# A transformer layer on one core: value halves in contiguous blocks, first loads reordered, the last items of self-attention written out, sign weights read back later

## What was changed

The values are laid out so that each block of 128 rows is contiguous: VectorE's transpose writes `(j s)` instead of `(s j)`, and the casts write `v` as four blocks of 128, from which a matmul takes its weights. `pT` and `v` exist twice, by the parity of the item. The first loads are issued in another order: ScalarE's queue has only W_K and W_Q, SyncE's has x tiles 0 to 3, W_V, x tiles 4 to 7, W_O, and after the first k projection the other eight x tiles; VectorE's first weight transposes move between the x tiles. The last head's four items are written out on every engine: the last k, q, v projections and scores come ahead of the value products of that head, which go into two banks in turn, and norm statistics and their application move among them. The signs of the gate and up weights are read back at the first head of the third batch of cross-attention instead of at its beginning.

```diff
-        pT = [sb(f"pT_{p}", [P, E, PCOLS], F32R) for p in ("hi", "lo")]
-        v = [sb(f"v_{p}", [P, E, VCOLS], F32R) for p in ("hi", "lo")]
+        pT = [[sb(f"pT{i}_{p}", [P, E, PCOLS], F32R) for p in ("hi", "lo")] for i in range(2)]
+        v = [[sb(f"v{i}_{p}", [P, NT, E, R], F32R) for p in ("hi", "lo")] for i in range(2)]
...
+        FIRST = ITEMS - B
+        Z_BANK = (z_bank, k_bank, z_bank, k_bank)
...
+        placed_probs = placed[:, :, 0:PCOLS]
+        placed_values = placed[:, :, PCOLS:SLAB].rearrange("p a (j s) -> p j a s", j=NT)
...
@@ SyncE
-                for t in range(B * NT):
+                def load_x(t):
                     sp.dma_start(acc[:, t, :], x_v[:, t, :]).then_inc(x_loaded[t], 16)
+
+                for t in range(NT):
+                    load_x(t)
+                load_projection(sp, "wv", wv, 0)
+                for t in range(NT, 2 * NT):
+                    load_x(t)
+                load_output(sp, 0)
+                sp.wait_ge(k_full, 1)
+                for t in range(2 * NT, B * NT):
+                    load_x(t)
...
+                loads(H - 1, 0, False)
+                exchange(FIRST + 2, 0)
+                loads(H - 1, 2, False)
+                keep_signs(H - 1, 0)
+                exchange(FIRST + 3, 1)
+                for m in (1, 2):
+                    keep_signs(H - 1, m)
@@ GpSimd
-                    nc.gpsimd.tensor_tensor(v[1][:], placed[:, :, PCOLS:SLAB], v[0][:].bitcast(F32), ALU.subtract).then_inc(v_lo, 1)
+                    nc.gpsimd.tensor_tensor(v[par][1][:], placed_values, v[par][0][:].bitcast(F32), ALU.subtract).then_inc(v_lo, 1)
                     pool.wait_ge(pv_hi, i * 2 + 2)
-                    nc.gpsimd.tensor_tensor(pT[1][:], placed[:, :, 0:PCOLS], pT[0][:].bitcast(F32), ALU.subtract).then_inc(p_lo, 1)
+                    nc.gpsimd.tensor_tensor(pT[par][1][:], placed_probs, pT[par][0][:].bitcast(F32), ALU.subtract).then_inc(p_lo, 1)
@@ TensorE
+                def values_product(i, b, bank):
...
-                            last_mm = nc.tensor.matmul(z_bank[:, j * P:S].rearrange("p (t a s) -> p t a s", a=E, s=R),
-                                                       v[vp][:].rearrange("p a (s j) -> p (a s) j", j=NT)[:, :, j],
-                                                       pT[pp][:].rearrange("p a (n s) -> p n a s", s=R)[:, p_at[j]:p_at[j] + NT - j],
+                            last_mm = nc.tensor.matmul(bank[:, j * P:S].rearrange("p (t a s) -> p t a s", a=E, s=R),
+                                                       v[b % 2][vp][:, j].rearrange("p a s -> p (a s)"),
+                                                       pT[b % 2][pp][:].rearrange("p a (n s) -> p n a s", s=R)[:, p_at[j]:p_at[j] + NT - j],
                                                        start=(n == 1), stop=(n == 3 * NT))
...
+                pe.wait_ge(k_lo, ITEMS - 1)
+                project("wk", B - 1, k_bank, k_full)
+                pe.wait_ge(q_lo, ITEMS - 1)
+                project("wq", B - 1, q_bank, q_full)
+                pe.wait_ge(v_turn, ITEMS - 1)
+                project("wv", B - 1, v_bank, v_full)
...
+                scores()
+                pe.wait_ge(w_lo["wo"], H)
+                values_product(FIRST, 0, Z_BANK[0])
+                values_product(FIRST + 1, 1, Z_BANK[1])
+                pe.wait_ge(logits_ready, ITEMS * NT)
+                output_product(FIRST)
+                values_product(FIRST + 2, 2, Z_BANK[2])
+                pe.wait_ge(o_added, FIRST * NT + NT)
+                output_product(FIRST + 1)
+                pe.wait_ge(o_added, FIRST * NT + 2 * NT)
+                output_product(FIRST + 2)
+                values_product(FIRST + 3, 3, Z_BANK[3])
+                pe.wait_ge(o_added, FIRST * NT + 3 * NT)
+                output_product(FIRST + 3)
@@ ScalarE
-                    nc.scalar.copy(v[0][:], placed[:, :, PCOLS:SLAB]).then_inc(pv_hi, 1)
-                    nc.scalar.copy(pT[0][:], placed[:, :, 0:PCOLS]).then_inc(pv_hi, 1)
+                    nc.scalar.copy(v[par][0][:], placed_values).then_inc(pv_hi, 1)
+                    nc.scalar.copy(pT[par][0][:], placed_probs).then_inc(pv_hi, 1)
...
                 load_projection(act, "wk", wk, 0)
                 load_projection(act, "wq", wq, 0)
-                load_projection(act, "wv", wv, 0)
-                load_output(act, 0)
@@ VectorE
-                    nc.vector.transpose(turned[:, :, PCOLS:SLAB].rearrange("p c (s j) -> p j c s", j=NT),
+                    nc.vector.transpose(turned[:, :, PCOLS:SLAB].rearrange("p c (j s) -> p j c s", j=NT),
                                         v_bank[:].rearrange("p (j c r) -> p j c r", c=E, r=R)).then_inc(v_turn, 1)
...
-                turn_weight("wk", 1)
-                turn_weight("wq", 1)
                 for name in BEGIN:
                     what, n = name[0], int(name[1:])
                     if what == "x":
+                        if n == 1:
+                            turn_weight("wk", 1)
+                        if n == 3:
+                            turn_weight("wq", 1)
                         if n == 4:
                             turn_weight("wv", 1)
+                        if n == 8:
                             turn_weight("wo", 1)
...
+                turn_probs(FIRST + 2, 0)
+                lo(kT, k_bank, k_hi, ITEMS, k_lo)
+                lo(qT, q_bank, q_hi, ITEMS, q_lo)
+                turn_ffn("wg", H - 1, 0)
+                turn_v(FIRST + 3, 1)
+                rows_of_scores(FIRST + 3, 3)
+                z_lo_of(0)
+                turn_probs(FIRST + 3, 1)
+                turn_ffn("wu", H - 1, 1)
+                add_outputs(FIRST, 0)
+                z_lo_of(1)
+                turn_ffn("wd", H - 1, 2)
+                stats(0)
+                add_outputs(FIRST + 1, 1)
+                z_lo_of(2)
+                apply(0)
+                add_outputs(FIRST + 2, 2)
+                stats(1)
+                z_lo_of(3)
+                apply(1)
+                add_outputs(FIRST + 3, 3)
@@ cross-attention, SyncE
-                signs.load(sp)
-
                 def step(b, h):
...
+                    if is_item(b, h, B - 2, 0):
+                        signs.load(sp)
```

More of the change, by code:

```diff
@@ L345, in loads, with step @@
                             load_output(sp, h + 2)
[L347 to L351, removed]
+                def step(h, b, more):
+                    exchange(h * B + b + 2, b % 2, lambda: loads(h, b, more))
                     if b == 3:
@@ L357, in _ @@
                     for b in range(B):
-                        step(h, b, True, False)
+                        step(h, b, True)
                 for b in range(B):
-                    step(H - 2, b, False, False)
-                for b in range(B):
-                    step(H - 1, b, False, True)
+                    step(H - 2, b, False)
+                loads(H - 1, 0, False)
[5 more added lines that the diff above has]
+                    keep_signs(H - 1, m)
                 for t, name in enumerate(("wk", "wq", "wv", "wo")):
@@ L400, in _, with step @@
                 halves_lo(0, 0)
-                def step(h, b, last):
+                def step(h, b):
                     if b == 0:
-                        if not last:
-                            weight_lo("wk", h + 2)
+                        weight_lo("wk", h + 2)
                         weight_lo("wo", h + 1)
-                    if b == 1 and not last:
+                    if b == 1:
                         weight_lo("wv", h + 2)
-                    if not (last and b == B - 1):
-                        halves_lo(h * B + b + 1, (b + 1) % 2)
-                    if b == 0 and not last:
+                    halves_lo(h * B + b + 1, (b + 1) % 2)
+                    if b == 0:
                         weight_lo("wq", h + 2)
-                    if last and b in (1, 2):
-                        norm_gpsimd(nc, pool, norm, k.minus_half, b - 1)
                 with pool.Fori(0, H - 1) as h:
                     for b in range(B):
-                        step(h, b, False)
-                for b in range(B):
-                    step(H - 1, b, True)
+                        step(h, b)
+                weight_lo("wo", H)
+                for b in range(1, B):
+                    halves_lo(FIRST + b, b % 2)
+                for b in range(2):
+                    norm_gpsimd(nc, pool, norm, k.minus_half, b)
             @block.tensor
@@ L439, in scores, with output_product @@
                         last.then_inc(scores_full, 1)
+                def values_product(i, b, bank):
+                    if not isinstance(i, int):
+                        pe.wait_ge(z_lo, i + 1)
+                    elif i > FIRST + 1:
+                        pe.wait_ge(z_lo, i)
+                    else:
+                        pe.wait_ge(z_lo, FIRST + 1)
+                    pe.wait_ge(v_lo, i + 1)
+                    pe.wait_ge(p_lo, i + 1)
```

(141 more changed lines are left out.)

## The program it belongs to

```python
# self-attention, then the residual and the norm
k = einsum('ihd,bpd->biph', W_K, x)
q = einsum('ihd,bpd->biph', W_Q, x)
v = einsum('ihd,bpd->biph', W_V, x)
scores = einsum('biph,biqh->biqp', k, q)
masked = scores * mask - 1e10 * (1 - mask)
attn = softmax(masked / sqrt(d_head))
z = einsum('biqp,biph->biqh', attn, v)
out = einsum('df,bqf->bqd', W_O, z_flat)
x = layernorm(x + out)
...
# cross-attention
x = layernorm(x + gamma * xattn(x, ctx, ctx))
...
# feed-forward: sign(W_g), sign(W_u), sign(W_d) on quantised rows
p = silu(xq @ sign(W_g).T) * (xq @ sign(W_u).T)
x = layernorm(x + p @ sign(W_d).T)
```

## Where the time went without the edit

| what | value |
|---|---|
| time, median of 3 (lowest, highest) | 1568.74 us (1568.39, 1570.93) |
| the profiled execution's own time; its span | 1572.35 us; 1570.5 us |
| TensorE busy, weight load busy | 95%, 77% of the span |
| VectorE, ScalarE, GpSimd busy | 71%, 46%, 41% |
| mean granted clock of TensorE | 0.978 |
| 500 to 580 us (amid self-attention): TensorE, VectorE, ScalarE, GpSimd busy | 80.00, 55.78, 33.93, 29.95 us of 80; granted clock 1.00 |
| 10 to 20 us: TensorE busy | 0.56 us of 10 |
| 20 to 30 us: TensorE busy | 6.35 us of 10; granted clock 0.63 |
| 1060 to 1070 us (first items of cross-attention): DMA | 404 GB/s |
| 1070 to 1080 us: TensorE busy | 2.08 us of 10; granted clock 0.60 |
| 1015 to 1110 us: GpSimd's idle time before cp_hi, ended by the DMA into rows_twice | 24.7 us in 2 waits, 17.2 us the longest |

### One profiled run, no edit

How to read it: one execution, slowest core, us unless ns; L and a number is a source line. 1 busy time by engine, 2 the same in 40 slices (tenths; PEclk the granted TensorE clock), 3 DMA queues, 4 the chain that set the end, 5 groups by cost and what they waited for, 6 DMA issues and landing times. The chain is left out here.

```text
span 1570.5 us, 24039 instructions
## 1 busy us (share of the span) xinstructions
PE 1487.8 (95%) x6988; PEld 1209.6 (77%) x7008; DVE 1115.8 (71%) x2368; ACT 718.0 (46%) x1549; POOL 636.9 (41%) x493
## 2 busy tenths in 40 slices
PE   5999999999999999999999999956999998999997
PEld 3788888888888888888888888844887765655564
DVE  3576767676666666766767676676999995787854
ACT  2434444444444343434343434325888873333332
POOL 1224243334242433342433324226887862433432
PEclk8999999999999999999999999977999999999999
DMA  6455656556656555565555565544221103000000
GB/s 161 131 145 164 150 157 150 154 161 161 158 154 156 154 159 147 165 156 156 154 159 151 159 150 142 144 119 156 61 60 51 38 14 108 1 28 0 27 28 27
DMA packets 193608, 185.09 MB, mean 118 GB/s; under 512 B 97056, under 2 KB 170784, under 8 KB 193312
## 3 DMA queue, kind: packets, MB, share of 16 engines
q1 hardware_dynamic: 189728, 183.56, 43.2%
q10 hardware_dynamic: 3840, 1.05, 0.3%
HBM read 113.25 MB, written 71.30 MB: 118 GB/s over the span
## 5 line engine op out<-in xcount | busy, mean ns | idle before, releaser
L538 ACT ACTIVATE probs<-probs,neg_max 128x128 f32<-128x128 f32 (+3 forms) x256 | 141.0, 552 | 377.9 <-DVE neg_max L647 377.9
L394 POOL TENSOR_TENSOR v_lo<-placed,v_hi 128x512 fp32r<-128x512 f32 x64 | 83.4, 1303 | 407.5 <-ACT v_hi L544 405.6
L396 POOL TENSOR_TENSOR pT_lo<-placed,pT_hi 128x1280 fp32r<-128x1280 f32 x64 | 188.8, 2949 | 0.0
L725 DVE SCALAR_TENSOR_TENSOR acc<-attn_bank,prob_recip,acc 128x512 f32<-128x512 f32 x256 | 175.0, 745 | 9.6 <-PE attn_bank L504 4.7
L1218 POOL TENSOR_TENSOR prod_lo<-prod,prod_hi 128x512 fp32r<-128x512 f32 x64 | 84.9, 1327 | 142.2 <-ACT prod_hi L1327 142.2
L622 DVE TENSOR_TENSOR zT_lo<-attn_bank,zT_hi 128x512 fp32r<-128x512 f32 x64 | 44.2, 691 | 118.9 <-ACT zT_hi L526 118.9
L622 DVE TENSOR_TENSOR qT_lo<-attn_bank,qT_hi 128x512 fp32r<-128x512 f32 x64 | 44.2, 691 | 107.7 <-ACT qT_hi L526 107.5
L504 PE MATMUL attn_bank<-woT_hi,zT_hi 128*128 128x512 f32 x256 | 101.4, 396 | 13.4 <-DVE zT_lo L622 13.4
L659 DVE STREAM_TRANSPOSE turned<-probs 128x256 f32<-128x256 f32 (+1 forms) x384 | 113.9, 362 | 0.0
L865 POOL TENSOR_SCALAR xprobs<-xprobs,xprob_recip 128x512 f32<-128x512 f32 x128 | 99.4, 792 | 34.1 <-DVE xprob_recip L1045 34.1
L1277 PE MATMUL y_bank<-wdT_f32r,prod_hi 128*128 128x512 f32 x256 | 110.7, 432 | 2.5 <-POOL prod_lo L1218 2.0
(11 more groups left out here) (145 smaller groups left out, 3956.0 us busy)
## 6 DMA issues: line engine op xcount, KB each, us to landing
turned_scratch<-turned SPq DMA_DIRECT2D x64, 896.0 KB, 3.8
placed<-turned_scratch SPq DMA_DIRECT2D x256, 224.0 KB, 4.2
rows_twice<-in_ctx_dram SPq DMA_DIRECT2D x64, 128.0 KB, 2.7
acc<-in_x_dram SPq DMA_DIRECT2D x16, 256.0 KB, 8.0
rows_twice<-in_L_ffn_W_g_dram SPq DMA_DIRECT2D x64, 64.0 KB, 3.1
rows_twice<-in_L_ffn_W_u_dram SPq DMA_DIRECT2D x64, 64.0 KB, 2.0
rows_twice<-in_L_ffn_W_d_dram SPq DMA_DIRECT2D x64, 64.0 KB, 3.1
sign_d_kept<-sign_d SPq DMA_DIRECT2D x16, 256.0 KB, 4.3
```

Of the source, the lines that this page charges most:

```text
L396: nc.gpsimd.tensor_tensor(pT[1][:], placed[:, :, 0:PCOLS], pT[0][:].bitcast(F32), ALU.subtract).then_inc(p_lo, 1)
L538: nc.scalar.activation(probs[:, cols], probs[:, cols], ACT.Exp, bias=low[:, par, t:t + 1], scale=-1.0, accum_out=total[:, par, t:t + 1]).t ...
L725: nc.vector.scalar_tensor_tensor(out=acc[:, b * NT + t, :], in0=s_bank[t][:], scalar=recip[:, b, t:t + 1], in1=acc[:, b * NT + t, :], op0= ...
```

## Forecast, written ahead of the run

TensorE, busy for all 80 us amid self-attention, was taken as the bound. Value product 44 us, start 7, last head 7 and start of cross-attention 6 sum to 64 us, giving 1505 us, range 1490 to 1522.

## Measured

The edit saved 4.2% of the run time.

| | before | after |
|---|---|---|
| time, median (lowest to highest) | 1569.84 us (1568.39 to 1572.73) | 1503.66 us (1502.57 to 1504.37) |
| ratio, 95% interval | | 0.9576 (0.9559 to 0.9592) |
| span of the profiled execution | 1570.5 us | 1500.8 us |

The account below looks back on a forecast made before the run.

Parts of the forecast that it names:

- The main cause: Value product amid self-attention: contiguous weights cut it from 2.67 to about 1.95 us, 0.72 us per item, about 44 us.
- three smaller terms: Start of the kernel 7 us, last head of self-attention about 7, start of cross-attention 7 less 1.
- VectorE would follow the shorter item: Amid self-attention: VectorE would be busy about 73% of the shorter step, so it should still follow.
- The start: Start of the kernel: without W_V and W_O loads ahead of ScalarE's first cast, first projection some 8 us sooner, 7 counted.
- The last head: Last head of self-attention: TensorE waits 13.4 us for low z; earlier scores and new order should return about 7.
- The late read of the signs: Start of cross-attention: GpSimd waits up to 17.2 us behind the signs, TensorE 7.1 for GpSimd; 7 counted, less 1.

## Review

### Why the prediction was right about the time, and where its terms missed

The forecast was 1505 us and 1503.66 us was measured. The main cause was the one it named: weights that TensorE read with a stride paced the value product, and contiguous ones gave back 48 to 49 of the 66 us. Of the three smaller terms one was too small and two too large; that they made up for each other, and that the time came out within 2 us, is luck.

**The main cause: the stride of the weights.** The forecast read that TensorE was never idle amid self-attention, that the value product's weights, every fourth element, loaded in 326 ns and contiguous ones in 190, and that the product took 2.67 us where the scores with the same widths took 1.91. Contiguous weights load in 189 ns, the product takes 1.87 us, and the item fell from 15.60 to 14.78 us. With the values in contiguous blocks and nothing else changed, the kernel before went from 1570.66 to 1521.89 us (ratio 0.968, 0.9663 to 0.9698); with the values alone interleaved again, the changed kernel took 1552.05 us. So 48 to 49 of the 66 us are theirs; the forecast said 44, with 1.95 us for the new product and so 0.72 us for each of 62 items; it was 48.3 / 60 = 0.80 for each of the 60 items in the steady part. That it is the read and not the layout written elsewhere was shown by the scores: with their weights read as every fourth column, and no layout changed, their loads rose from 190 to 325 ns and the twelve matmuls from 1.91 to 2.83 us, in a run of one execution.

The Trainium skill says on the page "Advanced Engine Details and Errata" (section Memory Cachelines, SBUF Cachelines) that SBUF has 16-byte lines and that accesses which each touch another line pay a penalty. Every fourth float32 is a step of 16 bytes, so by that rule every column of the weights falls on a line of its own; the trace agrees, 326 against 190 ns. With strided weights the value product's narrow matmuls went almost as slowly as the wide ones: three took 0.72 us at 512 columns and 0.65 at 128, from start to start. With contiguous weights three took 0.69 us at 512 columns and 0.28 at 128. The Trainium skill says on the page "TensorE: Matmul & The Clock Gate" (section Back-to-back issue gap) that the spacing of matmuls is set by the weight load and the matmul together; the trace agrees, 0.65 against 0.28 us.

**That VectorE would follow the shorter item** held: it was busy 57.13 us of the 80 after, and TensorE waited for nothing there. The forecast did not count that the new layout also shortens VectorE's transpose of the values, from 1.11 to 0.72 us in each item; as VectorE was not the limit, the time shows nothing of it. The second set of the halves was not needed: with the contiguous blocks and one set the item took 14.79 us.

**The start: mis-sized, 7 us forecast, 11.8 us in the trace.** The mechanism held: the forecast was that ScalarE casts x sooner when it need not issue the loads of W_V and W_O first. Its first cast began at 8.20 us in place of 18.75, and the first k projection at 14.81 us in place of 22.30, 7.5 us sooner. The step that failed was to stop counting there. The kernel before, two windows (us; busy us and number of TensorE, weight loads, VectorE, ScalarE, GpSimd; granted clock; DMA share; GB/s) and the timeline of TensorE:

```profile
10.00:20.00 10.00, 0.56 (x3) 0.16 (x1) 2.79 (x4) 2.53 (x4) 0.00 (x0) 0.69 1.09 332
20.00:30.00 10.00, 6.35 (x20) 4.95 (x20) 3.60 (x7) 2.90 (x6) 2.36 (x2) 0.63 0.44 67
...
22.30 2.05 PE L430 MATMUL attn_bank<-xT_hi,wkT_hi 128*128 128x512 f32 x4 [11.74 <-DVE xT_lo L684]
24.14 1.91 PE L430 MATMUL attn_bank<-xT_lo,wkT_hi 128*128 128x512 f32 x4
...
30.23 1.19 PE L430 MATMUL attn_bank<-xT_hi,wqT_hi 128*128 128x512 f32 x4 [1.59 <-POOL wqT_lo L389]
```

and the kernel after:

```profile
10.00:20.00 10.00, 6.19 (x25) 4.97 (x26) 4.13 (x6) 3.04 (x6) 2.54 (x2) 1.00 0.65 150
...
14.81 2.05 PE L447 MATMUL attn_bank<-xT_hi,wkT_hi 128*128 128x512 f32 x4 [3.81 <-DVE xT_lo L747]
16.65 1.55 PE L447 MATMUL attn_bank<-xT_lo,wkT_hi 128*128 128x512 f32 x4
18.04 1.10 PE L447 MATMUL attn_bank<-xT_hi,wkT_lo 128*128 128x512 f32 x4
```

Two things came on top. Before, TensorE waited 1.59 us for the low half of W_Q, whose high half ScalarE cast only behind the k projection, at 28.21 us; the changed kernel casts it ahead of that, at 14.12 us, and the pause between the first k and the first q projection fell from 2.7 to 0.9 us. The other is TensorE's granted clock. Before, TensorE was idle for 11.74 us ahead of the first k projection, which then ran at a granted clock of 0.50, the lower level of 1.2 GHz, and took 5.2 us. After, it took 4.2. The row of the kernel after says 1.00 from 10 to 20 us, but its first four matmuls took 16.65 - 14.81 = 1.84 us as before (24.14 - 22.30) and only the last four 18.97 - 18.04 = 0.93: the higher level, 2.4 GHz, came amid the projection.

This last part is luck of the run. With the same loads and the old order of the last head the projection took 5.2 us again at a granted clock of 0.50, and the first value product came at 61.2 us; the five runs with the new loads reached it at 58.7 to 61.2 us, 9.4 to 11.9 sooner than the kernel before. The remaining 1.4 us of the trace came later; there the granted clock fell once more in the kernel before (0.83 from 60 to 70 us) and not in the kernel after. The start was not undone alone; its share in the time is what is left, 66.2 - 48.8 - 3.2 - 2.9 = 11.3 us, if the parts add up.

**The last head: 7 us forecast, 2.9 measured; the step that failed is that earlier scores and the new order would take TensorE's waits for the low half of z away.** Measured from the last k projection to the last output matmul the stretch was 48.3 us before and 47.1 after, and 47.1 too with the old order and the rest of the change. The waits moved. The timeline of the kernel after shows it:

```profile
974.30 2.93 POOL L413 TENSOR_TENSOR pT_lo<-placed,pT_hi 128x1280 fp32r<-128x1280 f32 x1
...
977.18 1.03 POOL L187 TENSOR_TENSOR norm_rstd<-norm_var_eps,minus_half 128x4 f32<-128x4 f32 x1
...
978.25 1.92 DVE L155 TENSOR_SCALAR acc<-acc,norm_mean_var,norm_rstd 128x512 f32<-128x512 f32 x4 [5.07 <-POOL norm_rstd L187]
...
982.93 2.46 DVE L135 BATCH_NORM_STATS2 norm_stats<-acc 128x6 f32<-128x512 f32 x4
...
985.99 0.69 DVE L682 TENSOR_TENSOR zT_lo<-attn_bank,zT_hi 128x512 fp32r<-128x512 f32 x1
...
986.82 0.77 PE L483 MATMUL attn_bank<-woT_hi,zT_hi 128*128 128x512 f32 x1 [7.33 <-DVE zT_lo L682]
```

VectorE idles 5.07 us for the reciprocal root of the norm, which GpSimd takes up only behind the last low half of the probabilities; additions and norm statistics then run ahead of the last low half of z, and TensorE waits 7.33 us for it. Before, TensorE waited 13.4 us in all for low halves of z; after, 8.9 us, and 5.2 us for low halves of probabilities, 14.1 together; with the old order put back alone it waited 14.4 us for low halves of z, so the new order took nearly nothing off. What the written-out head does return is behind it: its SyncE queue issues cross-attention's first loads at 968 us, while self-attention still runs, and cross-attention's first matmul starts 1.8 us after the last output matmul instead of 4.5. With the old order put back alone the kernel took 1506.56 us, 2.9 more, with intervals that overlap.

**The late read of the signs: 6 us forecast, 3 measured.** With the early read put back alone the kernel took 1506.84 us, 3.2 more, with intervals that overlap, and 4.8 more by the trace in the stretch concerned. The step that failed was to put down GpSimd's wait of 17.2 us for context rows to the signs. The timeline of the kernel before:

```profile
1053.37 2.49 SPq L104 DMA_DIRECT2D rows_twice<-in_ctx_dram  x4
...
1056.90 0.33 SPq L127 DMA_DIRECT2D wgT<-sign_g_kept  x1
...
1058.56 0.62 POOL L850 TENSOR_SCALAR cp_hi<-rows_twice 128x512 fp32r<-128x512 f32 x1 [17.15 <-DMA rows_twice<-in_ctx_dram]
...
1060.57 3.49 SPq L104 DMA_DIRECT2D rows_twice<-in_ctx_dram  x4
...
1073.95 0.62 POOL L850 TENSOR_SCALAR cp_hi<-rows_twice 128x512 fp32r<-128x512 f32 x1 [7.54 <-DMA rows_twice<-in_ctx_dram]
```

The long wait ends with loads that were issued at 1053.37 us, ahead of the signs; for 12 of its 17 us GpSimd idled through the end of self-attention, before the loads were issued. With the late read kept and the old order of the last head put back it waited 17.05 us again, so that wait belongs to the old order and not to the signs. Only the second wait, 7.54 us, is for loads issued behind the signs, and behind it TensorE waited 7.1 us. With the early read put back into the changed kernel GpSimd waited once, for 8.2 us, and TensorE's 7.2 us of waiting made the stretch only 4.8 us longer. The same read made later costs nothing to be seen: from the first product of probabilities and values to the end the trace has 484.3 us, 484.5 before; the forecast had set 1 us aside.

### What to carry to other kernels

Where TensorE is never idle, compare the weight loads of its products with one another and the distance between matmul starts with their widths: a product whose narrow matmuls go as slowly as its wide ones is paced by its weight load, as it was here. A layout that makes the weights contiguous can be had for nothing if an earlier transpose or cast already writes the tile; here that transpose even became shorter. Before a wait is put down to a transfer, look at when the transfer that ended it was issued, and whether the engine had anything to do until then. A wait taken away at the end of a stage is worth only what the next engine in the chain can follow: here the last head stayed at 47 us under both orders.

### What the hardware showed

The strided read costs the same in two different products: 326 ns for a 128-column weight load of values and 325 of queries, against 189 and 190 contiguous. Strided loads then started about 0.23 us apart whatever the width of the matmul, 2.81 us from the first load to the next product's for the twelve of the values and 2.83 for those of the scores, against 2.04 and 1.90 contiguous.

A strided write cost time as well: VectorE's 128x512 transpose took 1.11 us when it wrote every fourth element and 0.72 us when it wrote runs of adjacent ones, in every run with the one layout or the other.
